# Moving PE's small work to later heads, three norms and two copies from DVE to ACT, and the row numbers ahead of the routing weights

**Profile.** The page is one execution under the profiler, slowest core; times in us unless marked ns, Lnnn a source line. Parts: engine busy times, 40 slices in busy tenths (PEclk is TensorE's granted clock), DMA queues, the critical chain, the costliest instruction groups (busy, mean ns, idle before and its releaser), DMA issues.

```text
span 804.7 us, 14627 instructions
## 1 busy us (share of the span) xinstructions
PE 574.3 (71%) x5091; PEld 387.9 (48%) x5091; DVE 585.7 (73%) x1231; ACT 393.0 (49%) x718; POOL 266.6 (33%) x407
## 2 busy tenths in 40 slices
PE   0783595696787876976977966552259998899934
PEld 0443443344444444443543443231248887788834
DVE  4586727868787778678687678664689999798923
ACT  0343223466356464554563565650156766677600
POOL 4000404214033142142151111110065777787540
PEclk9895578698698787786975967555569999999975
DMA  6200003434334343343343365671348889798632
GB/s 221 90 1 0 1 2 91 80 67 94 65 76 94 60 90 73 65 96 74 71 86 66 73 100 97 125 124 35 130 131 236 232 234 258 203 257 231 161 44 101
DMA packets 176408, 87.18 MB, mean 108 GB/s; under 512 B 139082, under 2 KB 168225, under 8 KB 176353
## 3 DMA queue, kind: packets, MB, share of 16 engines
q1 hardware_dynamic: 167521, 74.41, 38.0%
q0 software_dynamic: 8832, 12.06, 8.1%
HBM read 43.46 MB, written 9.44 MB: 66 GB/s over the span
## 4 chain that ended last, share of the span: by engine, by line
DVE 32%; PE 26%; issue 10%; ACT 8%; DMA 8%; POOL 7%; DVEq 7%; SPq 1%; ACTq 0%; POOLq 0%
DVE nmx L1503 8%; DVEq L1877 4%; ACT p16f L1205 4%; DMA ysum<-stage,scratch 4%; PE slot L817 3%; POOL ysum L662 3%; PE mbank L789 3%; PE slot L691 2%; DVE msb L1434 2%; PE mbank L691 2%; PE tbank L748 2%; PE tbank L745 2%; DVE rz L1440 1%; PE tbank L760 1%; ACT qT L1185 1%
## 5 line engine op out<-in xcount | busy, mean ns | idle before, releaser
L1205 ACT ACTIVATE p16f<-slot,nb,qsc 128x1024 f16<-128x1024 f32 x128 | 154.1, 1204 | 136.3 <-POOL nb L602 136.1
L1503 DVE TENSOR_REDUCE nmx<-slot 128x1 f32<-128x1024 f32 x128 | 156.2, 1220 | 54.8 <-PE slot L817 53.7
L817 PE MATMUL slot<-kT_flat,qT 128*128 128x512 bf16 x256 | 101.5, 487 | 45.2 <-ACT p16f L1205 45.0
L602 POOL TENSOR_SCALAR nb<-nmx,qsc 128x1 f32<-128x1 f32 x128 | 34.5, 270 | 261.4 <-DVE nmx L1503 249.2
L662 POOL DMA_INDIRECT ysum<-stage,scratch x46 | 78.4, 1705 | 44.3 <-DVE stage L1884 23.7
L574 POOL TENSOR_TENSOR rstd<-ve,neg_half 128x1 f32<-128x1 f32 x32 | 18.2, 568 | 150.4 <-DVE ve L1399 128.7
L828 PEld LDWEIGHTS obank<-vint,scratch 128*128 128x128 f16 x1024 | 46.9, 104 | 25.4 <-issue 9.5
L1323 ACT ACTIVATE ex_flat<-slot,scratch 128x256 f32<-128x256 f32 x115 | 55.4, 482 | 3.3 <-PE slot L691 3.3
L1301 ACT ACTIVATE stage<-obank 128x1024 f16<-128x1024 f16 x23 | 23.6, 1025 | 62.6 <-PE obank L1062 62.6
L1168 ACT ACTIVATE stage<-tbank 128x512 f32<-128x512 f32 x54 | 32.0, 598 | 43.1 <-PE tbank L748 43.0
L828 PE MATMUL obank<-vint,scratch 128*128 128x16 f16 x1024 | 47.8, 174 | 5.1 <-DMA scratch<-p16f 5.1
(11 more groups left out here) (348 smaller groups left out, 1483.0 us busy)
## 6 DMA issues: line engine op xcount, KB each, us to landing
scratch<-in_L_ffn_w_dram SPq DMA_DIRECT2D x46, 640.0 KB, 5.7
scratch<-p16f SPq DMA_TRANSPOSE x128, 3.1
cs_flat<-in_ctx_dram SPq DMA_DIRECT2D x1, 1024.0 KB, 5.9
xs<-in_x_dram SPq DMA_DIRECT2D x1, 1024.0 KB, 8.3
ysum<-scratch SPq DMA_DIRECT2D x1, 1024.0 KB, 4.5
xrows<-xr SPq DMA_DIRECT2D x8, 128.0 KB, 2.0
cs_flat<-ysum SPq DMA_DIRECT2D x2, 512.0 KB, 4.3
out_dram<-qm_flat SPq DMA_DIRECT2D x8, 128.0 KB, 1.8
```

Of the source, the lines that this page charges most:

```text
L602: nc.gpsimd.tensor_scalar(nb[:, s:s + 1], nmx[:, s:s + 1], qsc[:, s:s + 1], LN_P, ALU.mult, ALU.add).then_inc(bias_ready, 1)
L817: last = mm(slot[s % 2][:, t * 512:(t + 1) * 512], qT[:, s // 2, s % 2, :], kT[:, s // 2, t * 512:(t + 1) * 512], start=True, stop=True)
L1205: fn(p16[:, s % NP, :], slot[s % 2][:, :], ACT.Exp, scale=qsc[:, s:s + 1], bias=nb[:, s:s + 1], accum_out=sm[:, s:s + 1]).then_inc(exp_rea ...
L1503: nc.vector.tensor_reduce(nmx[:, s:s + 1], slot[s % 2][:, :], op=ALU.max, axis=AX.X, negate=True).then_inc(negmax_ready, 1)
```

**Old kernel.**

| | before |
|---|---|
| time, median of three runs | 809.13 us |
| profiled execution: its time / its span | 806.84 us / 804.7 us |
| PE / PE weight loads / DVE / ACT / POOL busy | 574.3 / 387.9 / 585.7 / 393.0 / 266.6 us |
| mean granted clock of PE, share of full speed | 0.788 |
| 210 to 450 us (batches): PE, DVE, ACT busy | 189.9, 183.2, 129.9 of 240 us |
| 570 to 600 us (routing, first tile): PE, DVE, ACT busy | 13.0, 21.5, 9.4 of 30 us |
| 620 to 700 us (tiles): PE, DVE, ACT busy | 75.5, 72.8, 53.2 of 80 us |

**Task.**

```python
x = x + tanh(g_xattn[0]) * L0_xattn(layernorm(x), ctx)     # 8 heads, attention inside a batch   ("a")
x = x + tanh(g_ffn[0]) * L0_ffn(layernorm(x), ...)         # down(silu(gate(x)) * up(x)), I = 768 ("ffn")
x = x + tanh(g_xattn[1]) * L1_xattn(layernorm(x), ctx)     # 16 heads over all 1024 keys,         ("c")
                                                           # q, k, v and the probabilities rounded to 8 bits
x = x + tanh(g_ffn[1]) * L1_ffn(layernorm(x), ...)         # 12 experts, top 3, I = 640           ("moe")

# L1_ffn, for each expert e:
mask = (top_idx == e).any(-1); cnt = (top_idx == e).sum()
w_e = sum(where(top_idx == e, ew, 0)) / max(cnt, 1)        # ew: softmax of the top 3 probabilities
h = relu(x @ w1[e] + b1[e]) @ w2[e] + b2[e]
out += mask[..., None] * (w_e * h)
```

**Change tried.** There are two parts. In the pipeline, the down product of the ffn (`ffn_down`) and the values of "a" (`columns_a(m, 1)`) leave `mbank` for the ring of two banks; the PE work in `mbank` from the down product on goes one or more steps later (down 5 to 6, the norm's transposes 7 to 9, queries 9 to 10, and so on). The norms 1, 2 and 3 go from DVE to ACT (`Identity` with scale and bias; POOL makes the bias in one more small operation), and so do the high half of the fused activations and the copies of the rounded queries, three on DVE and one on ACT. In the routing, the row numbers' one-hot operations release PE after each third, the sum of the routing weights on PE and the DVE work on those weights go behind the row numbers (the sum behind the first product of tile 0), and the bias of each tile comes from one product on PE in place of five multiplications and a reduction on DVE.

```diff
+        XUSES = ([("ffn", u) for u in range(FU)] + [("smax", u) for u in range(4)] + [("down", 0)]
+                 + [("smax", u) for u in range(4, NU)] + [("sexp", u) for u in range(NU)] + [("z", 0), ("uz", 0)])
         def xbank(kind, u):
-            return xring[{"ffn": u, "smax": FU + u, "sexp": FU + NU + u, "z": FU + 2 * NU}[kind] % 2]
+            return xring[XUSES.index((kind, u)) % 2]
...
 # POOL, root(n, k)
+                if k >= 1:
+                    pool.drain()
+                    last = nc.gpsimd.tensor_scalar(shift[:, k:k + 1], mv[:, k, 0:1], rstd[:, k:k + 1], -1.0,
+                                                   ALU.mult, ALU.mult)
...
 # PE
-            def ffn_down(n):
+            def ffn_down(n, shared=False):
                 pe.wait_ge(fuse_ready, n + 1)
+                if shared:
+                    pe.wait_ge(max_ready, NU * (n + 1) + 3)
+                bank = xbank("down", 0)
...
-                if s == 5 and has_b:
+                if s == 6 and has_b:
+                    ffn_down(n, has_a)
+                if s == 8 and has_a:
                     if first:
-                        pe.wait_ge(qT_ready, 2 * b + 2)
                         pe.wait_ge(vT_ready, m + 1)
                     else:
                         pe.wait_ge(low_ready["out"], t + 1)
-                    ffn_down(n)
-                if s == 7 and has_b:
-                    turn_x(n, 2, "q")
-                if s == 8 and has_a:
-                    pe.wait_ge(low_ready["q"], n + 1)
                     turn_max(m)
                 if s == 9 and has_b:
...
+                    turn_x(n, 2, "q")
+                if s == 10 and has_b:
                     queries(n)
-                if s == 10 and not first:
+                if s == 11 and not first:
                     project(t)
...
                 if s == 13 and has_a:
-                    if first:
-                        pe.wait_ge(qT_ready, 2 * n + 1)
-                    else:
-                        pe.wait_ge(low_ready["moe"], t + 1)
                     columns_a(m, 1)
...
 # ACT
+            def norm(n, k):
+                act.wait_ge(rstd_ready[k], n + 1)
+                fn(xn[k][:, :], xs[...], ACT.Identity, scale=rstd[:, k:k + 1], bias=shift[:, k:k + 1])
+            def high_fused(n):
+                act.wait_ge(ffn_read, FU * n + FU)
+                fn(fh[:, :, :], fa[:, :, :], ACT.Copy).then_inc(fused_high, 1)
+            def stack_q(n):
+                act.wait_ge(q_rounded, n + 1)
+                fn(dst, src, ACT.Copy, bias=-MAGIC).then_inc(q_stacked, 1)
...
 # DVE, split_fused and quantise_q
-                nc.vector.tensor_copy(fh[:, :, :], fa[:, :, :])
-                dve.drain()
+                dve.wait_ge(fused_high, n + 1)
                 tt(fl[:, :, :], fa[:, :, :], fh[:, :, :], ALU.subtract).then_inc(fuse_ready, 1)
...
-                for part in range(3):
-                    last = ts(qst[:, :, part * HD:(part + 1) * HD], q3, MAGIC, None, ALU.subtract)
...
 # PE, routing
-            pe.wait_ge(route_ready, 1)
-            for b in range(NB):
-                last = mm(obank[:, 0:2 * E], onesf[:, :], rw[:, b, :], start=(b == 0), stop=(b == NB - 1))
-            last.then_inc(route_summed, 1)
-
-            pe.wait_ge(hots_ready, 1)
-            for h in range(NH):
-                for jb in range(JB):
+            pe.wait_ge(bias_picks, 1)
+            mm(tbank[0][:, 0:NT * IT], rows[0:E * IT, :], pick_b1[...]).then_inc(bias_filled, 1)
+            for j in range(TOPK):
+                pe.wait_ge(hots_ready, j + 1)
+                for jb in range(j * NB, (j + 1) * NB):
+                    for h in range(NH):
...
+                if i == 0:
+                    pe.wait_ge(route_ready, 1)
+                    for b in range(NB):
+                        last = mm(tbank[1][:, 0:2 * E], onesf[:, :], rw[:, b, :], ...)
+                    last.then_inc(route_summed, 1)
...
 # DVE, routing: row numbers, the first low halves of weights, then es, pj, dp, ew, wq3, rw and eqt
-            b4 = [P, NT, IT, E]
-            for c in range(IT):
-                tt(eqt_b[:, :, c, :], eqt[:, :, :], ... , ALU.mult)
-            nc.vector.reduce_sum(bt[...], eqt_b[...], AX.X).then_inc(bias_tiles, 1)
...
             for i in range(NT):
                 for c in range(IT):
                     split_hidden(i, c)
                     if c < NPIECE and i + 1 < NT:
                         low_weights(i + 1, c)
+                if i == 0:
+                    tile_weights()
```

More of the change, by code:

```diff
@@ L613, in body @@
                         root(b + 3, 0)
-                    if s == 10 and not first:
+                    if s == 11 and not first:
                         root(b - 1, 3)
-                    if s == 13 and not first:
+                    if s == 14 and not first:
                         keep_rows(b - 1)
@@ L713, in scores_max @@
                 ring = len(banks) if banks else 2
-                if u >= ring:
-                    pe.wait_ge(max_ready, NU * n + u + 1 - ring)
-                elif banks is None:
+                if banks:
+                    if u >= ring:
+                        pe.wait_ge(max_ready, NU * n + u + 1 - ring)
+                elif u < 2:
                     pe.wait_ge(ffn_read, FU * n - 1 + u)
+                elif u == 5:
+                    pe.wait_ge(down_read, n)
+                else:
+                    pe.wait_ge(max_ready, NU * n + u - (1 if u != 4 else 0))
                 for t in range(2):
@@ L751, in columns_a @@
             def columns_a(n, what):
-                bank = mbank if what else xbank("z", 0)
+                bank = xbank("uz" if what else "z", 0)
                 if what == 0:
@@ L783, in ffn_up @@
                 last.then_inc(ffn_filled, 1)
-            def ffn_down(n):
+            def ffn_down(n, shared=False):
                 pe.wait_ge(fuse_ready, n + 1)
+                if shared:
+                    pe.wait_ge(max_ready, NU * (n + 1) + 3)
+                bank = xbank("down", 0)
                 for i in range(FT):
                     for part in (fh, fl):
-                        last = mm(mbank[:, 0:D], part[:, i, :], wd[:, i, :],
+                        last = mm(bank[:, 0:D], part[:, i, :], wd[:, i, :],
                                   start=(i == 0 and part is fh), stop=(i == FT - 1 and part is fl))
@@ L873, in m_use @@
                         pe.wait_ge(mT_ready, m + 1)
+                    else:
+                        pe.wait_ge(low_ready["out"], t + 1)
+                    turn_x(n, 2, "q")
+                if s == 10 and has_b:
                     queries(n)
-                if s == 10 and not first:
+                if s == 11 and not first:
                     if has_b:
@@ L878, in m_use @@
                     project(t)
-                if s == 11 and has_b:
+                if s == 12 and has_b:
                     if first:
@@ L884, in m_use @@
                     turn_q(n, 0)
-                if s == 12 and not first:
+                if s == 13 and not first:
                     if has_b:
@@ L1039, in _ @@
             last.then_inc(ranked, 1)
-            pe.wait_ge(route_ready, 1)
-            for b in range(NB):
-                last = mm(obank[:, 0:2 * E], onesf[:, :], rw[:, b, :], start=(b == 0), stop=(b == NB - 1))
-            last.then_inc(route_summed, 1)
-            pe.wait_ge(hots_ready, 1)
-            for h in range(NH):
-                for jb in range(JB):
-                    last = mm(slot[1][:, 512 * h:512 * h + NT], A[:, jb, h * P:(h + 1) * P], B[:, jb, :],
-                              start=(jb == 0), stop=(jb == JB - 1))
+            pe.wait_ge(bias_picks, 1)
+            mm(tbank[0][:, 0:NT * IT], rows[0:E * IT, :], pick_b1[0:E * IT, :, :].rearrange("p t i -> p (t i)"),
+               start=True, stop=True).then_inc(bias_filled, 1)
+            for j in range(TOPK):
+                pe.wait_ge(hots_ready, j + 1)
+                for jb in range(j * NB, (j + 1) * NB):
+                    for h in range(NH):
+                        last = mm(slot[1][:, 512 * h:512 * h + NT], A[:, jb, h * P:(h + 1) * P], B[:, jb, :],
+                                  start=(jb == 0), stop=(jb == JB - 1))
             last.then_inc(ids_filled, 1)
@@ L1086, in outputs @@
                     pe.wait_ge(y_ready, i - 1)
+                elif i == 1:
+                    pe.wait_ge(coef_ready, 1)
+                else:
+                    pe.wait_ge(bias_tiles, 1)
                 for h in range(NH):
@@ L1098, in _ @@
                 hidden(i)
+                if i == 0:
+                    pe.wait_ge(route_ready, 1)
+                    for b in range(NB):
+                        last = mm(tbank[1][:, 0:2 * E], onesf[:, :], rw[:, b, :], start=(b == 0), stop=(b == NB - 1))
+                    last.then_inc(route_summed, 1)
                 if i >= 1:
@@ L1150, in high @@
                    scale=UP).then_inc(high_ready[kind], 1)
```

(114 more changed lines are left out.)

88 lines of the change are left out of this document (25 added, 63 removed).

**Outcome.** New time over old: 1.0097, so slower.

The changed kernel takes 817.44 us (median of five runs, 815.04 to 832.18) against 808.07 us for the kernel before. The ratio is 1.0097, with an interval of 1.0069 to 1.0124: slower by about 1%, where 794 us was forecast.

The account below looks back on a forecast made before the run. The prediction took the batches to be paced by a chain through DVE, PE, ACT and POOL, with no engine full. Gains of 10 us in the batches and 5 us in the routing made 15 us, from 809 to 794 us, range 775 to 808.

Parts of the forecast that it names:

- DVE is relieved of 2.2 us a batch and the down product of a wait of 2.7 us; 1.5 us a batch of these, 10 us in all, reach the path: Batches: of 4.9 us offered to DVE and PE, 1.5 us a batch shorten the path, 10 us over 7 batches.
- the price of a handover to ACT: Batches: each operation moved from DVE adds a handover to ACT and back, about 0.64 us, against the gain.
- One step more is given for the down product's inputs: Batches: the down product no longer waits for `mbank` and its inputs get another step; PE idled 2.7 us a batch there.
- The strongest other side: Batches: ACT's new work delays an exponential, net 1.5 us a batch lost, about 816 us; slower by over 1% had chance 0.10.
- The routing gives 7 us and pays 2, net 5: Routing: the first gather starts about 7 us earlier, about 2 us come back at the tile weights, net 5 us.
- The tile weights between the splits: Routing: tile weights now stand between the splits of tiles 0 and 1, where DVE is busy, returning about 2 us.

**Why the prediction was wrong.**

The main cause is the order of work that came with moving PE's products to later steps. (A batch has 16 steps, one for each head of attention c.) In step 12 PE forms the column sums of attention a, 32 small products that need ACT's copy `stage`. ACT's two copies of the turned queries moved from step 11 to step 12, ahead of that copy, and norm 3, now an operation of ACT, joined them there. On POOL, the rows kept for the experts moved into step 14, ahead of the last root and bias. With the two pieces of ACT work put behind the `stage` copy and the rows put back a step, and nothing else changed, the kernel took 803.1 us in place of 816.3 us (the median of the changed kernel's runs of 815 to 817 us). That is 13.3 us, more than the whole loss of 8.3 us.

- **DVE is relieved of 2.2 us a batch and the down product of a wait of 2.7 us; 1.5 us a batch of these, 10 us in all, reach the path.** This is the step that failed. It took a share of the offered time as gained over the whole batch, with no row for that share, and looked only at the steps that lose work. What the runs show in its place, against 804.9 us with the routing part alone: the ring of two banks, at the old steps, took 801.8 us, 3.1 us less; the later steps, added to it, cost 21.0 us (822.8 us); the moves to ACT, added to these, gave back 6.5 us by the medians (816.3 us), with overlapping intervals. Even with the order put right, the whole part is worth 1.8 us (803.1 against 804.9 us), and not 10. The prediction also took 0.64 us as the price of a handover to ACT; in its row the profile names no engine that DVE waits for, so the row prices no handover.
- **One step more is given for the down product's inputs.** PE's wait ahead of the product did fall, from 2.6 to 1.3 us a batch (15.4 us in 6 and 9.2 us in 7 waits). But with it the other users of its old bank moved: the query product, the copies of the turned queries, the projection and norm 3 all came a step later, into the steps of the column sums of attention a. Steps 11 to 15 grew from 14.9 to 18.4 us a batch with the later steps and no move to ACT, while steps 4 to 7 did not shrink by more than the ring alone had brought (17.5 against 17.4 us).
- **The strongest other side: norms and copies stand on ACT ahead of an exponential that holds the slot, 816 us.** The time was met, the mechanism only in part, so the agreement is mostly luck. What waited in step 12 was the copy for the column sums, and behind it PE, 1.96 us in place of 0.41 us. Of the 1.79 us of ACT work put ahead of it, 1.19 us were the query copies, which are ACT's in both kernels. Without any move to ACT the wait was already 1.34 us and the kernel took 822.8 us. In step 14 ACT does wait 2.73 us for the shift of norm 1 with an exponential behind it, as this side had it; that step takes 4.6 us with the moves and 4.1 us without them, 3.2 us before.
- **The clock was not in the sum.** Behind a wait of 0.40 us the 32 column-sum products took 1.93 us in every batch looked at, in the kernel before, in the one with the ring at the old steps, and in the one with the order of ACT and POOL put right. Behind 1.33 us or more they took 1.93 us in 5 of 18 batches and 2.9 to 3.6 us in the other 13. PE's granted clock over the products is 1.00 where they take 1.93 us and 0.52 to 0.65 in the 13 others. That is up to 1.65 us a batch (3.58 less 1.93) on top of the wait itself. The Trainium skill, "TensorE: Matmul & The Clock Gate", part 1, says of this gate that "the default state is throttled, and activity releases the throttle". By that rule, the traces agree: the granted clock is lower in the slower batches (0.73 against 0.81 within one execution), and the slow sums come behind the longer idle time. But the same wait of 1.34 us stands ahead of sums of both kinds, so that wait alone does not decide it, and no run changed the idle time alone.
- **The routing gives 7 us and pays 2, net 5.** The gain was right: 7.2 us up to the row numbers. The price up to the first split of hidden values was right in size, 2.1 us, but came from a place that was not seen: the last of the four gathers for tiles 0 and 1 was in flight 6.04 us where it was 2.92 us, at a time when the queues move 250 to 400 GB/s. The tile weights between the splits, which the prediction counted, show little, since the stretch of the splits is 172.0 us against 171.7 us. In the two traces the end comes 3.9 us sooner after the last exponential (258.1 against 262.0 us); by the runs the part gained 2.6 us (1.0 to 4.7 us over the interval), where 5 was forecast.

Three things stay open. How the 13.3 us divide between the query copies and the kept rows was not run apart: with norm 3 alone behind the copy the kernel took 813.1 us, and in the traces, from there to the repaired order, step 12 gives 2.1 us a batch, step 11 takes 0.4 us back and step 14 gives 1.2 us, while steps 8 to 10 are 1.4 us longer. What the moves to ACT are worth is not settled: 6.5 us by the medians in the bad order, while in the good order the kernel with them and the later steps (803.1 us) is no faster than the one with neither (801.8 us), and the good order without them was not run. And the changed kernel's runs of 815 to 817 us have no trace.

**What to carry to other kernels.**

When several engines each keep a fixed order of small work, moving one product a step later moves all the users of its bank; look at the step where the last of them lands, and at what stands behind it in every engine's order, before counting what the first one gains. Put behind a critical copy whatever has slack, even if its inputs are ready earlier: three pieces of work in the wrong place cost 13 us here, about 2 us a batch. And a short idle time of PE can cost more than its length when the work behind it is on the path, since here the products behind it often ran at half clock.

**What the runs showed of the hardware.**

The granted clock makes the same code run in two rhythms. In one execution of the kernel with norm 3 moved, with DVE busy 40.79 us in both batches, a batch took 59 us at a mean granted clock of 0.73 and another 54.8 us at 0.81; PE's busy time, 45.02 and 40.74 us, is the difference. The 32 column-sum products took 1.93 us at a granted clock of 1.00, or up to 3.58 us at 0.52, nearly the factor of two between the two clock levels. Behind an idle time of 0.40 us they always took 1.93 us. Behind 1.33 us or more the slow form shows in 5 of 6 batches of the changed kernel, in 5 of 6 with all work back on DVE, and in 3 of 6 with norm 3 moved. Whether the longer idle time is the cause was not tested by itself.

The second half of the gather for tile 1 took 6.04 us in flight in place of 2.92 us when a load of weights had been issued just before it. That the load is the cause was not tested by itself.
